# A gated cross-attention and feed-forward block: two score tiles per exponential, another lag for V, and other orders at the borders of the stages

**Profile.** One profiled execution on the slowest core, in us unless ns is written; L12 is line 12 of the kernel. 1 busy time (PEld: TensorE's weight loads), 2 busy tenths in 40 slices (PEclk: granted clock), 3 DMA queues, 4 the chain that ended last, 5 costly groups with the idle time before them and its releaser, 6 DMA issues.

```text
span 2301.4 us, 45599 instructions
## 1 busy us (share of the span) xinstructions
PE 2218.5 (96%) x16632; PEld 1295.2 (56%) x16632; DVE 1700.9 (74%) x2673; ACT 1495.0 (65%) x3038; POOL 977.7 (42%) x905
## 2 busy tenths in 40 slices
PE   7998999999999999999999999988899999999999
PEld 6874466565565656656656656654455555444444
DVE  6776677787787787887887887876887666776663
ACT  5876788788888888888888888883323223233331
POOL 4674355576575665765756756661200000000000
PEclk9999999999999999999999999988999999999999
DMA  8886545555445446445456457676796355453531
GB/s 298 286 311 194 144 111 106 116 119 129 105 113 128 96 108 139 98 99 140 97 108 136 103 115 139 128 139 195 216 245 196 121 176 157 141 173 128 165 124 55
DMA packets 441327, 339.45 MB, mean 147 GB/s; under 512 B 366992, under 2 KB 388496, under 8 KB 440592
## 3 DMA queue, kind: packets, MB, share of 16 engines
q1 hardware_dynamic: 441104, 336.53, 55.9%
HBM read 184.68 MB, written 73.92 MB: 112 GB/s over the span
## 4 chain that ended last, share of the span: by engine, by line
POOL 37%; issue 29%; PE 26%; DVE 4%; ACT 2%; DMA 2%; POOLq 1%; SPq 0%; DVEq 0%; ACTq 0%
PE ps L1711 18%; POOL krs L798 15%; PE ps L1857 7%; POOL oinv L816 5%; POOL kms L793 5%; POOL qrs L760 4%; POOL osum L814 2%; POOL osum L821 2%; POOL oinv L818 1%; POOL ca L828 1%; ACT pairs L1094 1%; DMA x_blocks<-cn 1%; DVE raw L1526 0%; POOLq L65 0%; DMA w12q<-w_ternary 0%
## 5 line engine op out<-in xcount | busy, mean ns | idle before, releaser
L1772 PE MATMUL ps<-wk,cpair 128*128 128x512 f16 x4608 | 1118.4, 379 | 17.4 <-DVE khat L1466 7.4
L1486 DVE TENSOR_TENSOR plo<-pf,phi 125x448 f16<-125x448 f32 x768 | 568.9, 743 | 138.0 <-ACT phi L1053 134.5
L1772 PEld LDWEIGHTS ps<-wk,cpair 128*128 128x128 f16 x4608 | 394.2, 97 | 396.0 <-issue 13.0
L1062 ACT ACTIVATE pf<-ps 125x448 f32<-125x448 f32 x768 | 418.9, 545 | 132.8 <-PE ps L1792 127.8
L1053 ACT ACTIVATE phi<-pf 125x448 f16<-125x448 f32 x768 | 446.1, 581 | 8.6
L798 POOL TENSOR_TENSOR krs<-kms,mhalf 125x8 f32<-125x8 f32 x192 | 333.1, 1735 | 15.0
L793 POOL TENSOR_TENSOR kms<-kss,keps 125x8 f32<-125x8 f32 x192 | 104.9, 546 | 483.3 <-DVE kss L1450 483.3
L1816 PE MATMUL ps<-val,phi 125*128 125x65 f16 x3072 | 281.2, 193 | 19.2 <-DVE plo L1486 18.9
L1711 PE MATMUL ps<-xT,wT 128*128 128x448 f16 x1408 | 289.5, 353 | 10.5 <-ACT kept L1107 10.5
L1792 PEld LDWEIGHTS ps<-qT,kst 128*125 128x125 f16 x1536 | 210.7, 139 | 145.1 <-issue 0.5
L1792 PE MATMUL ps<-qT,kst 128*125 128x224 f16 x1536 | 278.5, 263 | 0.0
(11 more groups left out here) (134 smaller groups left out, 2802.3 us busy)
## 6 DMA issues: line engine op xcount, KB each, us to landing
gbuf<-in_wffn SPq DMA_DIRECT2D x66, 512.0 KB, 4.4
wraw<-in_wffn SPq DMA_DIRECT2D x66, 512.0 KB, 5.3
cstream<-in_ctx SPq DMA_DIRECT2D x48, 500.0 KB, 5.7
craw<-in_ctx SPq DMA_DIRECT2D x48, 500.0 KB, 4.7
hidden<-hf SPq DMA_DIRECT2D x88, 224.0 KB, 2.7
raw<-hidden SPq DMA_DIRECT2D x14, 1408.0 KB, 9.6
q_stacked<-qnat SPq DMA_DIRECT2D x28, 512.0 KB, 3.7
w_ternary<-w12q SPq DMA_DIRECT2D x22, 512.0 KB, 3.1
```

Of the source, the lines that this page charges most:

```text
L1062: act.activation(pf[0:KW, e % 6, :], bank(3 + e % 3)[0:KW, 0:2 * S], ACT.Exp, bias=LN128, scale=SCALE).then_inc(p_ready, 1)
L1486: dve.tensor_tensor(plo[0:KW, e % 6, :, 0:S], pf[0:KW, e % 6, :].rearrange("p (t n) -> p t n", t=2), phi[0:KW, e % 6, :, 0:S], ALU.subtrac ...
L1772: mm = pe.matmul(bank(pt)[:, :], cpair[:, n % RING, a, kc, :], wkp[g][:, w, kc, :], start=(kc == 0 and m == 0), stop=(kc == KC - 1 and m = ...
```

**Timings so far.**

| what | value |
|---|---|
| time, median of 3 runs | 2302.51 us (2301.71 to 2303.03) |
| profiled execution | 2303.21 us, span 2301.4 us |
| TensorE matmul busy | 2218.5 us, 96% of the span |
| TensorE weight load busy | 1295.2 us, 56% |
| VectorE busy | 1700.9 us, 74% |
| ScalarE busy | 1495.0 us, 65% |
| GpSimd busy | 977.7 us, 42% |

**Computes.**

```python
def block(x, ctx, g_xattn, g_ffn, Wq, Wk, Wv, w1, w2, w3):   # x 8x224x1024, ctx 8x750x1024
    xn = layernorm(x)
    q = heads(xn @ Wq.T);  k = heads(ctx @ Wk.T);  v = heads(ctx @ Wv.T)   # K and V interleaved in [Wk; Wv]
    q, k = rmsnorm(q), rmsnorm(k)
    att = softmax(q @ k.T * 32 ** -0.5) @ v
    x = x + tanh(g_xattn) * unheads(att)
    xn = layernorm(x)
    h = sigmoid(xn @ ternary(w1).T) * (xn @ ternary(w2).T)                # w1, w2: 2816x1024
    return x + tanh(g_ffn) * (h @ ternary(w3).T)                          # ternary: clip(round(w / mean|w|), -1, 1)
```

**Modification.** Two score tiles share one exponential, one rounding and one subtraction, each over 896 columns instead of 448, in every second round. Scores use four banks (2 to 5) instead of three, and the product with V follows five rounds behind the scores instead of three. K's rounded rows (knat) move to another address, and their clearing stands at the start of the units on VectorE's list instead of behind the first sums of squares. Of the loads, the first context tiles and the third K and V weight block move; the first two context tiles are rounded one half tile earlier. At the start of the first feed-forward product the copies no longer stand behind the last attention rows; the late normalised rows are spread from pieces 4 to 7 over pieces 4 to 13. Between the two feed-forward products the order of the roundings, gates and loads is another one.

```diff
@@ before line 29 @@
...
 SHIFT = 8
-LAG = 3
+LAG = 5
 OLAG = SHIFT + LAG + 6
@@ before line 174 @@
...
         craw = sb(pb, "craw", [P, 3, KC, KW], F32)
+        knat = sb(pb, "knat", [P, 2, HG, 4, DH], F16)
         kst = sb(pb, "kst", [P, 2, HG, KT * P], F16)
@@ before line 182 @@
...
         khat = sb(pb, "khat", [P, HG, DH], F32)
-        knat = sb(pb, "knat", [P, 2, HG, 4, DH], F16)
         gbuf = sb(pb, "gbuf", [P, D], F32)
@@ before line 329 @@
...
             if u == 0 and t < KT - 1:
-                return [t + 1]
+                return [t + 1] if t else []
             if u % G == G - 1 and u < U - 1:
@@ before line 337 @@
...
-        LATE_STATS, LATE_NORM, LATE_LOW = (0, 1), (2, 3), (4, 5, 6, 7)
+        LATE_STATS, LATE_NORM, LATE_LOW = (0, 1), (2, 3), (4, 7, 10, 13)
         EARLY_SPLIT = FJ + 12
@@ before line 406 @@
...
         W_B_SQUARES = {(0, 8): (0, 1), (0, 10): (2, 3), (1, 13): (0, 1), (1, 15): (2, 3)}
-        W_B_SUM = (3, 4)
+        W_B_SUM, W_B_BANK = (3, 4), (2, 5)
         W_B_SPLIT = {(0, 18): (0, 1), (0, 19): (2, 3), (0, 20): (4, 5), (0, 21): (6, 7),
@@ before line 417 @@
...
             return (2, 3, 4, 6)[h % 4]
+        def halves(m, e):
+            s = (e - 1) % 6
+            return m.rearrange("p s t q -> p (s t) q")[0:KW, 2 * s:2 * s + 4, :]
+        def exps(e):
+            s = (e - 1) % 6
+            return pf.rearrange("p s (t n) -> p (s t) n", t=2)[0:KW, 2 * s:2 * s + 4, :]
@@ before line 459 @@
...
             def step_a(i, par, last):
-                if i == NT - 1:
-                    sp.wait_ge(xT_ready, NT)
+                if i == NT - 2:
+                    sp.wait_ge(xn_ready, NT)
                     for n in range(2):
@@ before line 468 @@
...
                 for c in range(2):
+                    if 2 * i + c == 2 * NT - 1:
+                        sp.wait_ge(q_ready, 2 * NT)
+                        load_ctx(2)
+                        load_ctx(3)
                     if 2 * i + c:
...
                         load_stream(n)
-                if i in (7, 13):
-                    load_w_kv(i // 6)
+                if i == 7:
+                    load_w_kv(1)
...
-            sp.wait_ge(q_ready, 2 * NT)
-            load_ctx(2)
+            load_ctx(4)
             save_q(2 * NT - 1)
-            load_ctx(3)
-            load_ctx(4)
+            load_w_kv(2)
             load_ctx(5)
@@ before line 692 @@
...
                     load_hraw(0, 1)
+            sp.wait_ge(w3_ready, FJ)
+            sp.wait_ge(h_ready, product(NSP - 1, P4))
+            for ch in range(2):
+                load_hraw(1, ch)
             for half in range(2):
...
                 sp.wait_ge(hid_saved[i], 16 * NSP)
-            sp.wait_ge(w3_ready, FJ)
@@ before line 709 @@
...
                 sp.wait_ge(s, NSP)
-            sp.wait_ge(h_ready, product(NSP - 1, P4))
-            for ch in range(2):
-                load_hraw(1, ch)
             for tt in range(2):
@@ before line 951 @@
...
                     h = 2 * i + c
+                    if h == 2 * NT - 1:
+                        act.wait_ge(csc_ready, 1)
+                        ctx_high(0)
+                        ctx_high(1)
                     half(h, c)
...
                         half_high(h - 1, 1 - c)
-                    if h == 2 * NT - 1:
-                        act.wait_ge(csc_ready, 1)
-                        ctx_high(0)
                     if c == 0 and (not last or last == NT - 2):
@@ before line 1013 @@
...
                         for n in splits(u, t):
-                            if r == 1:
+                            if u == 0 and r == 13:
                                 act.wait_ge(csc_ready, NC // CB)
@@ before line 1043 @@
...
                                                "p (h d) -> p h d", d=VW), ACT.Copy).then_inc(o_ready, 1)
-                    if attends(k, r, SHIFT + 1):
+                    if attends(k, r, SHIFT + 1) and (r - SHIFT - 1) % 2:
...
                         R = (u - 1) * NQ + e
-                        act.wait_ge(p_ready, R + 1)
-                        if not (k == 1 and e < 6):
-                            act.wait_ge(pv_done, R - 5)
-                        act.activation(phi[0:KW, e % 6, :, 0:S],
-                                       pf[0:KW, e % 6, :].rearrange("p (t n) -> p t n", t=2), ACT.Copy
-                                       ).then_inc(phi_ready, 1)
-                    if attends(k, r, SHIFT):
+                        act.wait_ge(p_ready, R // 2 + 1)
+                        wait(act, pv_done, R - 5)
+                        act.activation(halves(phi, e)[:, :, 0:S], exps(e), ACT.Copy).then_inc(phi_ready, 1)
+                    if attends(k, r, SHIFT) and (r - SHIFT) % 2:
                         e = r - SHIFT
...
                         act.wait_ge(s_ready, R + 1)
-                        if not (k == 1 and e < 6):
-                            act.wait_ge(plo_ready, R - 5)
-                        act.activation(pf[0:KW, e % 6, :], bank(3 + e % 3)[0:KW, 0:2 * S], ACT.Exp,
+                        wait(act, plo_ready, R // 2 - 2)
+                        b0 = 2 + (e - 1) % 4
+                        act.activation(pf[0:KW, (e - 1) % 6:(e - 1) % 6 + 2, :], ps[0:KW, b0:b0 + 2, 0:2 * S], ACT.Exp,
                                        bias=LN128, scale=SCALE).then_inc(p_ready, 1)
@@ before line 1106 @@
...
-            act.wait_ge(att_ready, 2 * U)
             for n in range(NSP):
...
                     keep(n, i)
-                gate(n, 1)
+                if n == 0:
+                    act.wait_ge(att_ready, 2 * U)
+                if n < NSP - 1:
+                    gate(n, 1)
                 if n in LATE_LOW:
...
                     hidden_high(0, A11)
+            act.wait_ge(h_ready, product(NSP - 1, P4))
+            hidden_high(0, S1)
+            hidden_high(0, A22)
+            gate(NSP - 1, 1)
             gate(NSP - 1, 0)
-            act.wait_ge(h_ready, product(NSP - 1, P4))
-            act.wait_ge(w3_ready, FJ)
-            for s in (c11_ready, c22_ready, c12_ready):
-                act.wait_ge(s, NSP)
+            hidden_high(0, A12)
             for s in hf_ready:
-                act.wait_ge(s, NSP)
-            for which in HI_LO[1:]:
-                hidden_high(0, which)
+                act.wait_ge(s, NSP - 1)
             for m in range(NM):
                 more = m + 1 < NM
+                if m == 0:
+                    hidden_high(0, S2)
+                    for s in hf_ready:
+                        act.wait_ge(s, NSP)
                 keep_y(m, 0)
+                if m == 0:
+                    hidden_high(0, S3)
+                    act.wait_ge(c22_ready, NSP)
+                    hidden_high(0, S4)
                 if more:
-                    for which in (A11, S1, A22):
-                        hidden_high(m + 1, which)
+                    hidden_high(m + 1, A11)
                 keep_y(m, 1)
                 if more:
-                    hidden_high(m + 1, A12)
+                    hidden_high(m + 1, S1)
+                    hidden_high(m + 1, A22)
                 keep_y(m, 2)
                 if more:
+                    hidden_high(m + 1, A12)
                     hidden_high(m + 1, S2)
@@ before line 1261 @@
...
                     h = 2 * i + c
+                    if h == 2 * NT - 1:
+                        ctx_low(0)
                     if h:
...
                     if h == 2 * NT - 1:
-                        ctx_low(0)
+                        ctx_low(1)
                     if c == 0 and (not last or last == NT - 2):
@@ before line 1295 @@
...
             w_tables(0)
-            def clear_knat():
-                for c in range(2):
-                    dve.wait_ge(q_saved[c], 16 * NT)
-                dve.memset(knat[:, :, :, :, :], 0.0).then_inc(knat_clear, 1)
+            dve.memset(knat[:, :, :, :, :], 0.0).then_inc(knat_clear, 1)
@@ before line 1448 @@
...
                         dve.tensor_reduce(kss[0:KW, :], ksq[0:KW, :, :], AX_X, ALU.add).then_inc(kss_ready, 1)
-                        if Tb == 0:
-                            clear_knat()
                     if j == (2 if t == 1 else 1) and behind(k, t, 1):
@@ before line 1463 @@
...
                         wait(dve, klo_ready, Tb)
+                        if Tb == 0:
+                            for c in range(2):
+                                dve.wait_ge(q_saved[c], 16 * NT)
                         dve.scalar_tensor_tensor(
...
                     if w_late(u) and r == 4 * W_B_SUM[u] + 2:
-                        w_norm(w_late(u), bank(2)[:, 256:256 + WQ])
+                        w_norm(w_late(u), bank(W_B_BANK[u])[:, 256:256 + WQ])
                     if (u, r) in W_B_SPLIT:
@@ before line 1479 @@
...
                                           apply_absolute_value=True).then_inc(gsum_ready, 1)
-                    if attends(k, r, SHIFT + 1):
+                    if attends(k, r, SHIFT + 1) and (r - SHIFT - 1) % 2:
```

(32 more changed lines are left out.)

**Estimate beforehand.** TensorE was taken to bound the kernel nearly everywhere (busy 96% of the span), ScalarE the drain. Savings of 9 + 7 + 4 + 4, 24 us, took 2302.5 to about 2279 us, range 2268 to 2293.

**Outcome.** Run time went down by 1.3%.

The kernel takes 2273.24 us (median of 4 runs, 2273.06 to 2275.63) against 2302.77 us (2301.71 to 2303.95): 29.5 us less, a ratio of 0.9874 with a 95% interval of 0.9857 to 0.9891. The forecast was 2279 us, in a range of 2268 to 2293. The profiled execution has a span of 2271.4 us, 30.0 us less than before. One of the six executions of the first experiment's kernel took 2720.85 us at a mean granted clock of 0.79 and is left out of its figures.

A forecast was written before the change was run, and what follows sets the result against it.

The forecast's parts named there:

- The paired exponentials: In the attention loop: merging takes work from ScalarE and VectorE, which the loop does not wait for; almost nothing gained.
- the drain: After the last projection, bound by ScalarE: 6 us saved over 34 rounds, 2 given back by more lag; minus 4.
- 90 ns: Drain: estimated fixed cost per ScalarE instruction, saved once for two in exponential and rounding; 0.18 us times 34 rounds.
- The first feed-forward product: At its copies: 10.5 us of waits shrink as copies start before the last attention rows and normalisations spread; minus 8 to 9.
- The last product: At its start: 10.5 us of waits for kept results shrink as ScalarE no longer does six roundings first; minus 4.
- the border into the units: Into attention: earlier loads and clear cut waits for the first context tile and K's rows; minus 6, perhaps 8 with clock.
- The way to the other side: K tiles: doubled exponential delays K's rounded rows, 0.25 us for each of 192 tiles, 48 us, to 2327; slower 0.08.

The follow-up runs named there:

- the first experiment: Only the late normalised rows spread, at pieces 4, 7, 10 and 13 instead of 4 to 7, against the kernel before: 2296.57 us against 2303.27, ratio 0.9967.

**Why the prediction was right, and which of its steps were not.**

**The main cause of the 29.5 us is that TensorE waits less for ScalarE's list at the two feed-forward products, which take 23.5 of the 30.0 us of the profiled span.** There TensorE waited 10.5 us for kept copies in the first product and 10.5 us for kept results in the last one; after the change it waits 0 and 3.0, together 18.0 us less of the 23.5. Another 4.1 us are the same products in less busy time (470.2 to 467.5 and 236.4 to 234.9 us), and waits for weight blocks fell from 3.8 to 2.2. Three one-part kernels show it. With only the late normalised rows spread over pieces 4 to 13, where one such rounding had waited 2.48 us for a DMA in front of a copy, the first product shortened by 5.8 us (time ratio 0.9967). With only the wait for the last attention rows moved behind the first copies, it shortened by 5.7 us (0.9973). With only the orders around the last product, the last product shortened by 8.8 us and the first by 1.8 us (0.9948). That is 22.1 of the 23.5; the remaining 1.4 us appear with all parts together and are not assigned. Each alone, these three parts took 6.7, 6.7 and 11.6 us off the median time, the pairing 2.0 and the orders in front of the units 2.9. That is 29.9 in sum for all five parts of the change: the runs show no sign that the parts act on each other.

**The paired exponentials that the change is named after gave almost nothing.** Alone they took the kernel to 0.9992 of its time, with an interval of 0.9983 to 1.0002. The forecast said so for the reason that held: TensorE is busy 99% of the units (396.1 of 400 us between 600 and 1000 us), and work taken from ScalarE and VectorE there is not on the path. Of the stages only the drain, where ScalarE is the bound, gained: 3.8 us where 4 were forecast. The size came out as well: 90 ns were estimated for each instruction saved, without a row to go by, and the rows after give (545 + 581) less 936, which is 190 ns a round against an estimate of 180.

**The first feed-forward product was mis-sized: 14.7 us, not 8 to 9.** The forecast took the two waits (4.6 and 5.9 us) less a margin. It left out what follows a wait. After the 4.57 us of idle time the next two groups of eight products took 2.66 and 2.42 us where others take 1.68, at a granted clock of 0.64 in that stretch: 1.7 us. It also left out a wait of 2.6 us for a weight block near the end of that product, which is gone with the new orders around the last product alone, where the stage is 1.8 us shorter.

**The last product was mis-sized too: 8.8 us, not 4.** The forecast named the cause, six roundings in front of the kept results on ScalarE's list, but counted less than half of the 10.5 us of waits and gave no reason. ScalarE's list alone, in its new order, shortened the last product by 8.2 us (time ratio 0.9955): the first kept result came 11.1 us after the product's start instead of 14.8. Here too the clock paid back: before, behind a gap of 4.86 us for a kept result, 22 products took 7.18 us where 22 take 4.91, at a granted clock of 0.68.

**The step that failed in the other direction was the border into the units: minus 7 was forecast (6, or 8 with the clock).** With the orders in front of the units alone, K's first product started 3.9 us earlier than in the kernel before, the units took 1.3 us more, and the time fell by 0.7 to 5.8 us (ratio 0.9986, 0.9975 to 0.9997, of 2304.03). The forecast added up two waits, 4.1 us for the first context tile and half of 7.4 for K's rows, as if each could go by itself. But both lie one behind the other: TensorE starts earlier, and then waits for the chain of sums, root and khat, which tables and the clear on VectorE now hold up (the sums start 4.2 us after their squares are ready). The clear no longer stands in front of khat, yet that wait rose from 2.5 to 4.2 us. TensorE left it 4.8 us ahead of the kernel before, but its next products ran at a granted clock of 0.66, and at the last projection 2.6 us of the lead remained. How much of the units' 1.3 us is this border's stays open, since they vary by 2.4 us among kernels that leave them alone.

**So the time was right in part by errors that cancel.** The terms were 9, 7, 4 and 4 us; the stages show 14.7, about 2.6 (3.9 less 1.3), 8.8 and 3.9. Two were too small by about 5 each, one too large by about 4, and the sum of 24 lay 5.5 us below the 29.5 measured.

**The way to the other side existed, at a fifth of its price.** It was feared that doubled exponentials make K's rows late at 0.25 us for each of 192 tiles, 48 us. K's rows did become later: with the pairing alone TensorE waited 13.6 us for them between 300 and 1500 us, at 21 tiles, instead of 3.5 us at 7. That is 10.1 us more. But 5.8 us of issue waits (no releaser shown) and 1.5 us for the rests of the rounding vanished from the same stretch, so the waits rose by 2.8 us in all. That the longer exponential on ScalarE delays K's squares, as was feared, no run shows.

**What to carry to other kernels.**

A wait at a stage border can be worth more than its own length on TensorE, by the slow products that follow it: 1.7 us behind 4.57 us and 2.3 behind 4.86 here, none behind the 2.6 us for a weight block. Read both from the timeline around the wait, not from the wait's row alone: with the pairing alone the waits for kept copies fell from 10.5 to 7.5 us, and the first product was no shorter, since TensorE's busy time in it rose from 470.2 to 473.3 us. When the engine named in such a wait is far from busy, look at what stands in front of the awaited instruction on that engine's list: here a rounding that waited for a DMA and six roundings that waited for sums cost more than merging 768 exponentials and as many roundings into 384 gave. Two waits that follow each other do not add up: when the first goes, the engine comes earlier to the second, which grows unless its own chain starts earlier too.

**What the runs showed of the hardware.**

VectorE's subtraction of two tiles and some of GpSimd's operations hold each other up. In the kernel after, the subtraction over 896 columns takes 1.072 us at the least (median 1.093), but up to 2.674. The 102 that began while GpSimd ran the root of K's sums took 1.09 to 1.13 us and were not held up. The 74 that took more than 1.2 us all began while GpSimd ran a sum, difference or product on rows of the attention, and ended 0.94 to 0.96 us after it. The longest one, with GpSimd's operation beside it:

```profile
1311.37 2.13 POOL L854 TENSOR_TENSOR cn<-ca,cn 112x1024 f16<-112x1024 f32 x1
1311.78 2.67 DVE L1505 TENSOR_TENSOR plo<-pf,phi 125x896 f16<-125x896 f32 x1
```

GpSimd's operation ends at 1313.50. The subtraction ends at 1314.45, which less 1.08 us is 1313.37: it did nearly all its work after GpSimd had finished, not at half speed beside it. The other way round, K's sum and root on GpSimd, 0.199 and 1.639 us in the median, beside a subtraction and a scaling on VectorE:

```profile
1323.40 1.08 DVE L1505 TENSOR_TENSOR plo<-pf,phi 125x896 f16<-125x896 f32 x1
1323.56 0.97 POOL L804 TENSOR_TENSOR kms<-kss,keps 125x8 f32<-125x8 f32 x1 [0.96 <-DVE kss L1468]
...
1324.40 1.25 DVE L1258 SCALAR_TENSOR_TENSOR cpair<-craw,csc,cpair 128x1000 f16<-128x1000 f32 x1
...
1324.61 2.53 POOL L809 TENSOR_TENSOR krs<-kms,mhalf 125x8 f32<-125x8 f32 x1
...
1327.18 0.43 DVE L1485 SCALAR_TENSOR_TENSOR khat<-ps,krs 125x256 f32<-125x256 f32 x1 [1.13 <-POOL krs L809]
```

The sum ends with the subtraction (1324.53 and 1324.48), and the root takes 0.89 us more than its median beside a scaling of 1.25 us. Together 1.66 us are lost, and at the next tile's start TensorE waits 0.86 us for khat. The Trainium skill states this in "SBUF — State Buffer", section "Who interferes with whom": a VectorE instruction with two SBUF inputs contends with a GpSimd instruction that reads SBUF, and the port pair that they share is an exclusive lock. These rows agree; the subtractions of 1.09 to 1.13 us beside the root show that such a GpSimd instruction need not hold VectorE up for its whole length. That such meetings are behind all 21 waits for K's rows that TensorE has between 300 and 1500 us in the kernel after was not tried.
